# Separate mask-tile rings, g tiles and x loaded from ScalarE's queue, batched scales, and dots ahead of g_lo

## The diff under test

Mask tiles get two rings of three buffers: slots 0 to 2 for mask sums and 3 to 5 for g, after the first 24 mask-sum tiles, which use all six. ScalarE issues the g tiles and most of x; SyncE keeps the mask-sum tiles, xg, xres and the stores, with the last three moved a few pairs. GpSimd computes the layernorm scales of two pairs of blocks (four blocks) at a time instead of two blocks, and VectorE takes statistics one pair further ahead. The dots for the next group stand between g_all and g_lo of a pair instead of behind all else. Indices into `half` shift with its larger size, which is left out below.

```diff
@@ -36,7 +36,7 @@
     RAW = 6
     RG = 3
     RH = 3
-    EARLY = 3
+    SPLIT = 24
     LATE = 5
     FIRST = 2
     assert D == 2 * P and NB == 32 and NG == 8
@@ -70,22 +70,27 @@
     assert len(CONV) == NPAIR and len(CONV_AT) == NPAIR
-    LOADS = []
-    for k, c in enumerate(BEFORE):
-        LOADS.append(("conv", CONV_AT[c]))
-        if c[0] == 0 and c[1] >= PG - EARLY:
-            LOADS.append(("g", c[1] - (PG - EARLY)))
-    for p in range(NPAIR):
-        if p + EARLY < NPAIR:
-            LOADS.append(("g", p + EARLY))
-        LOADS += [("conv", CONV_AT[c]) for c in AFTER[p]]
-    LOAD_AT = {t: k for k, t in enumerate(LOADS)}
-    assert len(LOADS) == 2 * NPAIR
+    SLOT, last = {}, {}
+    for k in range(NPAIR):
+        if k == SPLIT:
+            for p in range(NPAIR):
+                t, i = ("g", p), RAW // 2 + p % (RAW // 2)
+                SLOT[t] = (i, SLOT[last[i]][1] + 1, last[i])
+                last[i] = t
+        t, i = ("conv", k), (k % RAW if k < SPLIT else k % (RAW // 2))
+        SLOT[t] = (i, SLOT[last[i]][1] + 1 if i in last else 1, last.get(i))
+        last[i] = t
     RUNS = sorted([(ENDS[g] + 2, "conv", g) for g in range(NG)] + [(PG * g + PG + 1, "attn", g) for g in range(NG)])
     RUN_AT = {(kind, g): k for k, (_, kind, g) in enumerate(RUNS)}
+    BATCH = [(0,), (1,)] + [(q, q + 1) for q in range(2, PG, 2)]
+    BATCH_OF = {q: i for i, qs in enumerate(BATCH) for q in qs}
     l_dram = nc.dram_tensor("l_scratch", [NG, GB, P], F32, kind="Internal").ap()
...
@@ -232,29 +237,28 @@
             return g * (3 * GB)
         def tile_wait(eng, t):
-            k = LOAD_AT[t]
-            eng.wait_ge(adj_in[k % RAW], 16 * (k // RAW + 1))
+            slot, use, _ = SLOT[t]
+            eng.wait_ge(adj_in[slot], 16 * use)
+        def load_adj(eng, kind, i):
+            slot, _, before = SLOT[kind, i]
+            if before and before[0] == "conv":
+                eng.wait_ge(conv_done, 2 * before[1] + 2)
+            elif before:
+                eng.wait_ge(stt_done, 2 * before[1] + 2)
+            g, q = CONV[i] if kind == "conv" else (i // PG, i % PG)
+            eng.dma_start(raw[:, slot, :, :].rearrange("p s i -> p (s i)"), adjt[g * PG + q, :, :]).then_inc(adj_in[slot], 16)
+        def load_x(eng, q):
+            if q >= XS // 2:
+                eng.wait_ge(xn_done, 2 * (q - XS // 2) + 2)
+            s = (2 * q) % XS
+            eng.dma_start(xin[:, s:s + 2, :], xb[:, 2 * q:2 * q + 2, :]).then_inc(x_in[q % (XS // 2)], 16)
         @block.sync
         def _(sp):
-            def load_x(q):
-                if q >= XS // 2:
-                    sp.wait_ge(xn_done, 2 * (q - XS // 2) + 2)
-                s = (2 * q) % XS
-                sp.dma_start(xin[:, s:s + 2, :], xb[:, 2 * q:2 * q + 2, :]).then_inc(x_in[q % (XS // 2)], 16)
-            def load_adj(k):
-                kind, i = LOADS[k]
-                if k >= RAW:
-                    used_by, u = LOADS[k - RAW]
-                    if used_by == "conv":
-                        sp.wait_ge(conv_done, 2 * u + 2)
-                    else:
-                        sp.wait_ge(stt_done, 2 * u + 2)
-                g, q = CONV[i] if kind == "conv" else (i // PG, i % PG)
-                sp.dma_start(raw[:, k % RAW, :, :].rearrange("p s i -> p (s i)"), adjt[g * PG + q, :, :]).then_inc(adj_in[k % RAW], 16)
             def load_xg(g):
                 if g == 1:
                     sp.wait_ge(xn_done, NB)
@@ -273,29 +277,28 @@
                 sp.wait_ge(fin_done, g + 1)
                 sp.dma_start(ob[:, g * GB:(g + 1) * GB, :], xres[:, :, :]).then_inc(out_done, 16)
-            load_x(0)
-            load_adj(0)
-            load_x(1)
-            load_x(2)
-            for k in range(1, len(LOADS)):
-                kind, i = LOADS[k]
-                if kind == "conv" and i < len(BEFORE) and CONV[i][0] == 0 and CONV[i][1] + 2 < PG:
-                    load_x(CONV[i][1] + 2)
-                load_adj(k)
-                if kind == "g" and i >= EARLY:
-                    p = i - EARLY
-                    if p == 1:
-                        load_xg(1)
-                    if p == 2:
-                        load_res(0)
-                    for g in range(NG - 1):
-                        if g and p == PG * g - 3:
-                            load_xg(g + 1)
-                        if p == PG * g + 27:
-                            store_out(g)
-                        if p == PG * g + 30:
-                            load_res(g + 1)
-            load_res(NG - 1)
+            load_x(sp, 0)
+            load_adj(sp, "conv", 0)
+            load_x(sp, 1)
+            for k in range(1, len(BEFORE)):
+                load_adj(sp, "conv", k)
+            k = len(BEFORE)
+            for p in range(NPAIR):
+                for c in AFTER[p]:
+                    if k < NPAIR:
+                        load_adj(sp, "conv", k)
+                        k += 1
+                if p == 1:
+                    load_xg(1)
+                    load_res(0)
+                for g in range(NG - 1):
+                    if g and p == PG * g - 5:
+                        load_xg(g + 1)
+                    if p == PG * g + 25:
+                        store_out(g)
+                    if p == PG * g + 28:
+                        load_res(g + 1)
+            assert k == NPAIR
             for ib in range(GB):
                 sp.wait_ge(fin_done, NG + ib)
                 sp.dma_start(ob[:, (NG - 1) * GB + ib, :], xres[:, ib, :]).then_inc(out_done, 16)
...
             pool.wait_ge(const_done, 5)
-            def to_rstd(q):
-                b, s = 2 * q, (2 * q) % XS
-                pool.wait_ge(mv_done, b + 2)
-                pool.tensor_scalar(veps[:, s:s + 2], mv[:, s:s + 2, 1], LN_EPS, 1.0 / (XSC * XSC), ALU.add, ALU.mult).then_inc(pow_step, 1)
-                pool.wait_ge(pow_step, 4 * q + 1)
-                pool.tensor_tensor(rstd[:, b:b + 2], veps[:, s:s + 2], half[:, 0:2], ALU.pow).then_inc(pow_step, 1)
-                pool.wait_ge(pow_step, 4 * q + 2)
-                pool.tensor_tensor(mr[:, s:s + 2], mv[:, s:s + 2, 0], rstd[:, b:b + 2], ALU.mult).then_inc(pow_step, 1)
-                pool.wait_ge(pow_step, 4 * q + 3)
-                pool.tensor_scalar(nmr[:, b:b + 2], mr[:, s:s + 2], -1.0, None, ALU.mult).then_inc(pow_step, 1)
+            def to_rstd(i):
+                b, e = 2 * BATCH[i][0], 2 * BATCH[i][-1] + 2
+                w, t = e - b, slice((2 * BATCH[i][0]) % XS, (2 * BATCH[i][0]) % XS + e - b)
+                pool.wait_ge(mv_done, e)
+                pool.tensor_scalar(veps[:, t], mv[:, t, 1], LN_EPS, 1.0 / (XSC * XSC), ALU.add, ALU.mult).then_inc(pow_step, 1)
+                pool.wait_ge(pow_step, 4 * i + 1)
+                pool.tensor_tensor(rstd[:, b:e], veps[:, t], half[:, 0:w], ALU.pow).then_inc(pow_step, 1)
+                pool.wait_ge(pow_step, 4 * i + 2)
+                pool.tensor_tensor(mr[:, t], mv[:, t, 0], rstd[:, b:e], ALU.mult).then_inc(pow_step, 1)
+                pool.wait_ge(pow_step, 4 * i + 3)
+                pool.tensor_scalar(nmr[:, b:e], mr[:, t], -1.0, None, ALU.mult).then_inc(pow_step, 1)
             def rest_16(q):
                 s = (2 * q) % (2 * XN)
@@ -361,8 +365,8 @@
             to_rstd(0)
             to_rstd(1)
             for q in range(PG):
-                if q + 2 < PG:
-                    to_rstd(q + 2)
+                if q % 2 == 0 and q // 2 + 2 < len(BATCH):
+                    to_rstd(q // 2 + 2)
                 rest_16(q)
             for p in range(NPAIR):
...
@@ -375,6 +379,8 @@
         def _(act):
             act.dma_start(acol[:, :], a_cols).then_inc(wst_in, 16)
             act.dma_start(wst[:, :, :].rearrange("p c f -> p (c f)"), wsat).then_inc(wst_in, 16)
+            load_x(act, 2)
+            load_x(act, 3)
             act.wait_ge(const_done, 5)
             act.activation(warm[:, :], half[:, 0:1], ACT.Exp).then_inc(warm_done, 1)
             act.wait_ge(wst_in, 32)
...
             def norm(q):
-                act.wait_ge(pow_step, 4 * q + 4)
+                act.wait_ge(pow_step, 4 * BATCH_OF[q] + 4)
                 if q >= XN:
                     act.wait_ge(xl16_done, q - XN + 1)
                     act.wait_ge(xlo_done, q - XN + 1)
...
             for q in range(PG):
                 norm(q)
+                if q + XS // 2 < PG:
+                    load_x(act, q + XS // 2)
                 if q >= 1:
                     to_cap(q - 1)
...
@@ -504,8 +512,13 @@
                 if p < NPAIR:
                     to_exp(2 * p)
                     to_exp(2 * p + 1)
-                if p >= 1:
+                if p == 0:
+                    for i in range(RAW // 2):
+                        load_adj(act, "g", i)
+                else:
                     to_hi(p - 1)
+                    if p - 1 + RAW // 2 < NPAIR:
+                        load_adj(act, "g", p - 1 + RAW // 2)
                 if p == NPAIR:
```

(54 more changed lines are left out.)

## The computation

```python
h = max(layernorm(x), 0)                        # x: 4096 x 256
def gnn(x, adj):                                # called with x = h; adj: 4096 x 4096 of 0 and 1
    attn_a = sigmoid(concat([adj @ x, x]) @ Wa.T + ba)
    attn_b = sigmoid(concat([adj @ x, x]) @ Wb.T + bb)
    hd = x @ W_sa
    scores = (hd @ a_left)[:, None] + (hd @ a_right)[None, :]
    e = where(adj != 0, exp(-leaky_relu(scores, 0.01)), 0)
    attn = e / (e.sum(1) + 1e-5)
    return sigmoid(attn_a * (attn @ hd) + attn_b * (adj @ (x @ W_gcnb) + b_gcnb))
out = x + gnn(h, adj)
```

## Where the time went without the edit

| what | before |
|---|---|
| median of 3 runs | 725.94 us (722.01 to 727.57) |
| the profiled execution | 729.78 us, span 727.7 us |
| TensorE (PE) busy | 665.1 us, 91% |
| VectorE (DVE) busy | 553.3 us, 76% |
| GpSimd (POOL) busy | 470.7 us, 65% |
| ScalarE (ACT) busy | 403.7 us, 55% |
| DMA read and written | 149.56 and 4.21 MB, 211 GB/s over the span |
| mean granted TensorE clock | 0.974 |

### Profiler output for the unedited kernel

The page is one execution under the profiler, slowest core; times in us unless marked ns, Lnnn a source line. Parts: engine busy times, 40 slices in busy tenths (PEclk is TensorE's granted clock), DMA queues, the critical chain, the costliest instruction groups (busy, mean ns, idle before and its releaser), DMA issues.

```text
span 727.7 us, 9048 instructions
## 1 busy us (share of the span) xinstructions
PE 665.1 (91%) x3016; PEld 441.0 (61%) x3016; DVE 553.3 (76%) x926; ACT 403.7 (55%) x603; POOL 470.7 (65%) x232
## 2 busy tenths in 40 slices
PE   3789899899989999799988997999988999799996
PEld 1234476567666766466655675667655666567685
DVE  5866679677897779766896779994985679676694
ACT  4666465556546564546535564572664555555473
POOL 4877475666586567665584666894586457666782
PEclk9799999999999999999998999999999999999999
DMA  8898953976579656976589543995379656786620
GB/s 279 202 334 309 367 179 132 218 273 192 184 118 354 238 177 169 241 269 206 184 104 356 175 157 132 207 362 170 138 96 395 221 178 142 199 311 200 203 87 29
DMA packets 59549, 154.35 MB, mean 212 GB/s; under 512 B 9328, under 2 KB 25328, under 8 KB 59504
## 3 DMA queue, kind: packets, MB, share of 16 engines
q1 hardware_dynamic: 53408, 150.49, 66.8%
q10 hardware_dynamic: 6096, 3.30, 1.9%
HBM read 149.56 MB, written 4.21 MB: 211 GB/s over the span
## 4 chain that ended last, share of the span: by engine, by line
PE 59%; DVE 17%; DMA 15%; issue 5%; POOL 3%; ACT 1%; SPq 0%; DVEq 0%; ACTq 0%
DMA raw<-in_adjt 12%; PE attn_ps L764 11%; PE attn_ps L765 11%; PE attn_ps L766 11%; PE conv_ps L747 10%; PE conv_ps L748 10%; DVE junk L561 7%; PE post_ps L775 5%; DVE g_all L594 4%; DVE g_lo L601 3%; DMA xin<-in_x 2%; POOL xl L328 1%; PE post_ps L801 1%; DVE s_lo L609 1%; DMA wst<-in_wsat 1%
## 5 line engine op out<-in xcount | busy, mean ns | idle before, releaser
L349 POOL TENSOR_TENSOR esum<-esum,g_all 128x1024 f32<-128x1024 f32 x120 | 377.0, 3142 | 217.8 <-DVE g_all L594 213.4
L423 ACT ACTIVATE e_ps<-lbc,nr 128x512 f32<-128x512 f32 x256 | 169.8, 687 | 176.3 <-DVE g_all L594 151.3
L764 PE MATMUL attn_ps<-g_hi,x_hi 128*128 128x512 f32 x512 | 214.0, 418 | 12.6 <-DVE g_lo L601 10.6
L601 DVE TENSOR_TENSOR g_lo<-g_all,g_hi 128x1024 fp32r<-128x1024 f32 x128 | 204.0, 1594 | 15.7 <-ACT g_hi L430 15.7
L747 PE MATMUL conv_ps<-raw,xh 128*128 128x512 bf16 x448 | 178.7, 399 | 25.5 <-DMA raw<-in_adjt 25.5
L765 PE MATMUL attn_ps<-g_hi,x_lo 128*128 128x512 f32 x512 | 201.8, 394 | 0.0
L766 PE MATMUL attn_ps<-g_lo,x_hi 128*128 128x512 f32 x512 | 201.2, 393 | 0.0
L594 DVE SCALAR_TENSOR_TENSOR g_all<-e_ps,cap,raw 128x512 f32<-128x512 f32 x256 | 179.1, 740 | 19.6 <-issue 14.2
L748 PE MATMUL conv_ps<-raw,xl 128*128 128x512 bf16 x448 | 177.7, 397 | 0.0
L430 ACT ACTIVATE g_hi<-g_all 128x1024 fp32r<-128x1024 f32 x128 | 134.3, 1049 | 37.7 <-PE attn_ps L766 35.4
L764 PEld LDWEIGHTS attn_ps<-g_hi,x_hi 128*128 128x128 f32 x512 | 97.5, 191 | 40.2 <-DVE g_lo L601 14.8
(11 more groups left out here) (66 smaller groups left out, 483.5 us busy)
## 6 DMA issues: line engine op xcount, KB each, us to landing
raw<-in_adjt SPq DMA_DIRECT2D x256, 512.0 KB, 4.6
xin<-in_x SPq DMA_DIRECT2D x16, 256.0 KB, 5.2
xres<-in_x SPq DMA_DIRECT2D x8, 512.0 KB, 9.9
xg<-in_x SPq DMA_DIRECT2D x7, 512.0 KB, 13.1
out<-xres SPq DMA_DIRECT2D x7, 512.0 KB, 12.8
lbc<-l_scratch ACTq DMA_DIRECT2D x8, 256.0 KB, 7.9
wraw<-in_weights ACTq DMA_DIRECT2D x1, 514.0 KB, 3.3
out<-xres SPq DMA_DIRECT2D x4, 128.0 KB, 1.8
```

Source lines behind the costliest of these rows:

```text
L349: pool.tensor_tensor(s, s, src, ALU.add).then_inc(esum_done, 1)
L423: act.activation(e_ps[:, n % 2, :], lbc[:, g % 2, :], ACT.Exp, bias=nr[:, j:j + 1], scale=-(1.0 - SLOPE)).then_inc(exp_done, 1)
L601: dve.tensor_tensor(g_lo[:, p % RH, :, :], g_all[:, p % RG, :, :], g_hi[:, p % RH, :, :].bitcast(F32), ALU.subtract).then_inc(glo_done, 1)
L764: pe.matmul(attn_ps[:, f, :], x_hi[:, j, cols], hi, start=(j == 0), stop=False)
```

## Measured

The kernel now needs 0.8% more time.

The changed kernel takes 731.58 us (median of 20 runs, 728.08 to 738.05) against 725.85 us (20 runs, 722.01 to 730.69): a ratio of 1.008, interval 1.0056 to 1.0105. It is 0.8% slower.

What follows compares the result with a forecast made beforehand. TensorE, busy 91% of the span, was taken to bound the kernel, so only its idle time could be won. 726 - 16 - 6 - 2 = 702 us, plus 3 us for new waits: 705 us, range 694 to 722.

Steps and rivals of the forecast that it cites:

- -16 us for mask tiles: TensorE's once-a-group waits for mask-sum tiles: two rings and g tiles on ScalarE's queue remove 16 of 25.5 us.
- -6 us for the start phase: Start phase: x freed from mask loads, half as many GpSimd scale steps; 6 of 11.1 us waiting for xl go.
- -2 us for the dots: Dots in front of g_lo may start before GpSimd and be short, but delay g_lo: 0 to -4 us, say -2.
- 3 us added for new waits: Added to the sum because a ring of three has less slack when transfers are slow: 3 us.
- strongest way to the other side: Three dots behind GpSimd's sum delay g_lo some 3 us in four pairs per group: about 735 us; slower by over 1% 0.08.

## Looking back

### Why the prediction was wrong: one term had its size, two had the wrong sign

The prediction was 705 us, from three terms on 726 us: -16 us for mask tiles, -6 us for the start phase, -2 us for the dots, and 3 us added for new waits. The kernel took 731.58 us. The change holds one gain and two losses, and the losses together are larger. The main cause of the slowdown is the dots in front of g_lo: with them put back behind g_lo the changed kernel took 720.17 us, 0.988 of the kernel before instead of 1.008.

- **Mask tiles, -16 us: the size held, the reason given did not.** TensorE's waits for them fell from 25.5 to 6.0 us. With nothing but the two rings and the g tiles on ScalarE's queue the kernel took 707.22 us against the 727.0 us of the kernel before on that chip, a ratio of 0.972. The prediction had SyncE stand still until a store has landed (13.2 us in all), and the tiles come in one burst behind that. The trace of the kernel before shows something else. Each of the eight late tiles in the loop was issued before SyncE's wait for a store to land, one of them some 80 us ahead of the first store. Each was issued within 3 us behind a wait of 2 to 8 us for a buffer from which VectorE still made g_all, and then took 10 to 15 us to land where the median is 4.6 us. So, as the trace reads, the mask-sum tiles stood behind the buffers of the g tiles, for which SyncE waited 319.7 us in all, and had too little time left when transfers were slow. After the change the buffers that they wait for are their own, and only xg, xres and the stores still share their queue. Why transfers are slow there, and whether the own ring or the second queue brings the gain, no run shows. The Trainium skill, in "DMA: Bandwidth & Descriptors" under "Issuing engines are not separate DMA queues", says that to issue from several engines saves only the time of issuing. The trace agrees that transfers are no faster (a tile lands 4.6 us after its issue before, 4.6 and 4.2 us on the two queues after). But the gain here is not time of issuing: it is that a tile no longer stands behind an issue that waits for something else. The earlier places of xg, xres and the stores, which the prediction did not price, are no part of the gain: alone in the kernel before they made it 1.6% slower (737.79 us).

- **Dots, -2 us: wrong, they cost about 2.0% by the ratios, some 12 to 14 us.** The prediction read that a dot waits out GpSimd's sum, and hoped that in front of g_lo it would start before the sum does. The first dot does so and takes 0.41 us. But a block has three dots: GpSimd starts 0.16 us behind the first, and the second then takes 2.60 us, with g_lo behind it. In the last block of six of the seven groups the third dot takes 2.6 us too, as GpSimd then adds to `xres`; the prediction did not see that sum, although in the block that it read, of the kernel before, the second dot waited it out (2.61 us). Before, g_lo went first and the blocked dots came after it. So g_lo comes late in the four pairs of each group that have dots, and TensorE waited 24.6 us for it in place of 10.6 us. Not every late g_lo stalls TensorE: of the 24.6 us, 13.9 us came behind the six blocks with two slow dots, 8.2 us behind four of the other 22. That GpSimd is the cause, and not the place of the dots by itself, is shown by the kernel in which GpSimd starts its sum, and what follows it, only after the dots: they stay in front of g_lo, each takes about 0.4 us but for a few, the waits for g_lo are 0.6 us, and the kernel takes 720.83 us, 0.988 of the kernel before. The prediction named this as its strongest way to the other side, at 735 us, and gave slower by over 1% a chance of 0.08; what failed was the weighing. The sum has a term as if what holds for the first dot held for all three.

  The Trainium skill, in "SBUF — State Buffer" under "Who interferes with whom", has the rule: a VectorE instruction with two inputs in SBUF contends with a GpSimd instruction that reads SBUF, and the order of issue decides who is blocked. The trace agrees: the dots have two such inputs, 2.60 us behind the sum and 0.41 us ahead of it. What it adds is that a row of short VectorE instructions does not keep GpSimd out: in all 28 blocks it got in behind the first.

- **Start phase, -6 us: wrong, it costs about 1.1% by the ratios, some 6 to 8 us.** The prediction counted GpSimd's saved steps and the freed transfers of x. But scales of four blocks have to wait for the x of the later pair, and GpSimd computes the first xl only behind the scales of the third and fourth pair. GpSimd's waits for statistics rose from 15.3 to 29.4 us, and the loop began at 92.8 us in place of 85.3 us. With the scales of two blocks and the statistics two pairs ahead as before, and x still on ScalarE's queue, it began at 82.9 us, and the kernel took 727.20 us, 0.994 of the kernel before. With x back on SyncE's queue and the scales of four it began at 95.0 us and took 736.93 us. So the scales, with the order of the statistics that goes with them, are the cause, and the queue of x is not. These starts are of one execution each: with scales of four the loop began between 88.1 and 95.0 us in the four kernels that have them, with scales of two between 82.7 and 85.8 us in the six others. Nor did the freed transfers bring anything: VectorE waited 18.9 us for x with x on ScalarE's queue and scales of two, 18.7 us before.

- **What was added for new waits, 3 us: too little and in the wrong place.** Waits do not simply vanish. In the kernel with the dots and the start phase put back, tiles cost 5.9 us in place of 25.5 us, but g_lo 16.8 us in place of 10.6 us. And when the waits for g_lo were taken away by the late sum, those for tiles came back, 25.3 us. Each of the five late tiles in the loop of that kernel was issued right behind a store, before which SyncE had waited 5 to 15 us for GpSimd's `xres`, and landed 13 to 15 us after its issue; the stores landed after 11.6 us, in the changed kernel after 3.5 us. Why these transfers were slow was not taken apart.

Step by step, the ratio to the kernel before was 0.972 with the rings and the second queue alone, 0.977 with the new places of xg, xres and the stores (not settled, the intervals overlap), 0.988 with the new start phase, and 1.008 with the dots in front of g_lo. Steps of one chain must end at the measured +0.8%; that the last two do not depend on each other is shown by the kernel with the dots in front and the old start phase, 0.997.

### What to carry to other kernels

Ahead of a move on VectorE, look at what GpSimd does in that moment: a short instruction with two SBUF operands in front of critical work was cheap here only as long as GpSimd did not start in between, and a row of three was cut behind the first each time. To split a queue and its ring paid here where an issue that waits for one buffer holds back transfers that do not need it; to find that out, take a tile that came late and look when it was issued and what the queue waited for just before. Batching small steps saves work on an engine and adds the wait for the last input of the batch; in this start phase, fed tile by tile, the second was the larger.

### What was not expected of the hardware

A stall of TensorE can cost more than its length. After 2.68 us without work the matmuls of the changed kernel came 0.43 us apart for 3 us, where they come 0.23 us apart otherwise. The granted clock of the stretch from 120 to 130 us is 0.83; the matmuls 0.43 us apart run at the lower of the two levels, 1.2 GHz in place of 2.4 GHz. In TensorE's timeline:

```profile
120.73 0.39 PE L779 MATMUL attn_ps<-g_lo,x_hi 128*128 128x512 f32 x1
123.80 0.50 PE L777 MATMUL attn_ps<-g_hi,x_hi 128*128 128x512 f32 x1 [2.68 <-DVE g_lo L614]
...
124.87 0.63 PE L777 MATMUL attn_ps<-g_hi,x_hi 128*128 128x512 f32 x1
125.29 0.63 PE L778 MATMUL attn_ps<-g_hi,x_lo 128*128 128x512 f32 x1
...
127.78 0.40 PE L778 MATMUL attn_ps<-g_hi,x_lo 128*128 128x512 f32 x1
128.02 0.40 PE L779 MATMUL attn_ps<-g_lo,x_hi 128*128 128x512 f32 x1
```

Seven steps of about 0.43 us lie between 124.44 and 127.43 us, each 0.2 us longer than at the higher level: 1.4 us on top of the 2.68 us. It is not so behind every stall: behind those of 2.11 us at 210.49 us and 2.10 us at 289.04 us no matmul was slowed like this. In the loop of the changed kernel 45 matmuls took 0.63 us as these do, with the dots behind g_lo 25; at 0.2 us each that is 4 us, an estimate. This goes some way to explain why the 7.2 us by which the waits for g_lo differ with the dots in front and behind (24.6 and 17.4 us) are less than the 12 to 14 us by which the times differ. The rest stays open: in the traces, each of one execution, the loop from the first to the last attention matmul is only 6 to 10 us longer with the dots in front (622.7 against 616.8 us, and 626.0 against 616.5 us with the old start phase).

The other surprise is GpSimd's sum itself: started 0.16 us behind a g_lo of 1.21 us it took 3.31 us, and behind a short dot 2.49 us; the shortest took 2.35 us. So VectorE seems to block GpSimd as well, and the blocked time to be counted in the sum's own length. Its 120 sums took 377.0 us before and 357.0 us after, a gain of 20 us on an engine that TensorE did not wait for in the loop.
